# A graph-attention layer with residual norm on one core: factor steps through a PSUM bank, and the norm's last step on ScalarE

**Profiler page.** One profiled execution on the slowest core, in us unless ns is written; L12 is line 12 of the kernel. 1 busy time (PEld: TensorE's weight loads), 2 busy tenths in 40 slices (PEclk: granted clock), 3 DMA queues, 4 the chain that ended last, 5 costly groups with the idle time before them and its releaser, 6 DMA issues.

```text
span 2696.5 us, 57457 instructions
## 1 busy us (share of the span) xinstructions
PE 2585.8 (96%) x23910; PEld 1210.5 (45%) x23910; DVE 2219.1 (82%) x2157; ACT 2235.1 (83%) x2942; POOL 2239.2 (83%) x1064
## 2 busy tenths in 40 slices
PE   7979999999999999999999999999999999999996
PEld 6833333345443543535444454435444454445443
DVE  3377877888889889888888888898898889898886
ACT  2269999889887988889878998879878898789885
POOL 1058888989988898889988899889988899889984
PEclk9999999999999999999999999999999999999998
DMA  5333334434343434434434433433435343333431
GB/s 141 124 67 31 26 25 33 56 26 47 31 72 25 40 33 48 56 28 45 32 40 56 40 34 31 72 30 35 40 40 64 25 43 29 42 31 33 40 33 40
DMA packets 149731, 120.21 MB, mean 45 GB/s; under 512 B 5344, under 2 KB 137696, under 8 KB 149472
## 3 DMA queue, kind: packets, MB, share of 16 engines
q0 software_dynamic: 139776, 83.90, 34.9%
q1 hardware_dynamic: 9696, 32.64, 3.8%
HBM read 300.94 MB, written 16.91 MB: 118 GB/s over the span
## 4 chain that ended last, share of the span: by engine, by line
PE 72%; DVE 11%; ACT 10%; issue 6%; DMA 1%; SPq 0%; DVEq 0%; POOL 0%; ACTq 0%; POOLq 0%
PE psum L822 52%; ACT mask L420 8%; DVE e L701 7%; PE psum L858 5%; PE psum L748 4%; PE psum L841 3%; PE psum L863 3%; PE psum L778 2%; PE psum L784 2%; ACT W L407 1%; DVE z L679 1%; ACT adjT L369 1%; DVE t L624 1%; PE psum L755 0%; PE psum L878 0%
## 5 line engine op out<-in xcount | busy, mean ns | idle before, releaser
L701 DVE SCALAR_TENSOR_TENSOR e<-r,q,psum 128x1024 f32<-128x1024 f32 x1664 | 2014.6, 1273 | 361.1 <-ACT adjT L369 358.3
L420 ACT ACTIVATE mask<-e,negq 128x1024 uint8<-128x1024 f32 x1792 | 1921.6, 1148 | 278.8 <-PE psum L863 278.8
L822 PE MATMUL psum<-e,W 128*32 128x512 f32 x16384 | 2081.1, 595 | 65.5 <-DVE e L701 32.7
L822 PEld LDWEIGHTS psum<-e,W 128*32 128x32 f32 x16384 | 776.5, 110 | 1034.0 <-issue 632.8
L318 POOL TENSOR_SCALAR e<-r,q 128x1024 f32<-128x1024 f32 x384 | 1095.6, 2853 | 116.7 <-PE psum L841 105.6
L328 POOL TENSOR_TENSOR e<-e,adjT 128x1024 f32<-128x1024 f32 x384 | 922.3, 2402 | 31.0 <-ACT adjT L369 7.5
L858 PE MATMUL psum<-mask,wM 128*8 128x512 bf16 (+1 forms) x3584 | 467.4, 379 | 0.0
L282 POOL DMA_DIRECT2D adj<-in_adj x256 | 200.1, 782 | 149.1 <-PE psum L748 143.8
L863 PE MATMUL psum<-adjT,wA 128*30 128x512 fp8e4 x1024 | 270.1, 394 | 0.0
L858 PEld LDWEIGHTS psum<-mask,wM 128*8 128x8 bf16 (+1 forms) x3584 | 161.1, 88 | 164.5 <-issue 98.2
L369 ACT COPY adjT<-psum 128x512 f32<-128x512 f32 x256 | 137.7, 594 | 42.3 <-PE psum L748 42.3
(11 more groups left out here) (91 smaller groups left out, 512.7 us busy)
## 6 DMA issues: line engine op xcount, KB each, us to landing
adj<-in_adj POOLq DMA_DIRECT2D x256, 256.0 KB, 7.0
r<-r_rows SPq DMA_DIRECT2D x7, 2048.0 KB, 10.4
e<-in_x SPq DMA_DIRECT2D x16, 512.0 KB, 3.6
y_rows<-e POOLq DMA_DIRECT2D x16, 512.0 KB, 2.9
z<-y_rows POOLq DMA_DIRECT2D x16, 512.0 KB, 7.9
out<-z SPq DMA_DIRECT2D x16, 512.0 KB, 2.6
z<-in_L_gnn_weight SPq DMA_DIRECT2D x1, 256.0 KB, 2.7
sumT<-in_L_gnn_proj_w SPq DMA_DIRECT2D x1, 256.0 KB, 8.5
```

The costliest lines, as they stand in the source:

```text
L420: nc.scalar.activation(mask[:, S % 2 * H + h, :, 1], e[:, e_slot(S, h), :], ACT.Sign, bias=negq[:, s, h:h + 1]).then_inc(mask_ready, 1)
L701: nc.vector.scalar_tensor_tensor(e[:, e_slot(S, h), :], r[:, c % 2, h, :], q[:, s, h:h + 1], words[:, :, s % I], ALU.max, ALU.mult).then_i ...
L822: ins = nc.tensor.matmul(psum[h * DT:(h + 1) * DT, a * NK + k, :], W[:, s, h, k * DT:(k + 1) * DT], e[:, e_slot(S, h), a * HB:(a + 1) * HB ...
```

**Old kernel.**

- time, median of 3 runs: 2696.55 us (2695.76 to 2698.17)
- the profiled execution: 2698.26 us, span 2696.5 us, granted TensorE clock 0.995
- busy: TensorE / VectorE / ScalarE / GpSimd: 96% / 82% / 83% / 83%
- chain that ended last: PE 72%, DVE 11%, ACT 10%; L701 (scores) 7%, L679 (normalise) 1%
- from the `rstd` step of chunk 0 (L675, 730.9 us) to that of chunk 1 (1042.14 us): 311.2 us
- first scores of two groups with one `turn_back` on TensorE each: 898.04 and 916.85 us: 18.81 us
- L701, a score on VectorE: x1664: 2014.6 us busy; 358.3 us idle before them, ended by ScalarE's copy L369
- L679, normalise on VectorE: x64: 57.4 us busy, mean 907 ns
- L376, ScalarE's copy of 128x256: x64: mean 372 ns

**Computes.**

```python
support = (x @ weight).reshape(-1, H, D).transpose(1, 0, 2)
f1 = einsum('hnd,hd->hn', support, weight_u[..., 0])[:, None, :]
f2 = einsum('hnd,hd->hn', support, weight_v[..., 0])[:, :, None]
masked = leaky_relu(f1 + f2, 0.2) * adj                 # a score of 0 counts as no edge
e = where(masked != 0, exp(masked - rowmax), 0)
attn = e / e.sum(axis=2)                                # 0 where the sum is 0
out = einsum('hnm,hmd->hnd', attn, support)             # heads side by side
out = out + bias + x @ proj_w.T + proj_b
return layernorm(x + out)                               # (v - mean) / sqrt(var + 1e-5)
```

**Modification.** Seven of the small tiles between the steps to the factors (`dm`, `dZ`, `t1`, `den`, `ex`, `dif`, `pos`) become slices of the PSUM bank `TB`, into which a chunk's sums are turned back; four results stay in SBUF, so that a step with two tensor operands has at least one in PSUM. The steps that add two halves become reductions over both halves, and there are 16 steps in place of 17. TensorE waits for the last step before it writes that bank again. The norm's last step leaves VectorE: a new step `shift` makes -mean * rstd, and ScalarE applies Identity with scale and bias to four 128x256 tiles at tile 53 and four at tile 57. The last chunk still normalises on VectorE.

```diff
@@ -99,19 +99,13 @@
         mv = sb("mv", [P, 2 * J, 2], fp32)
         std = sb("std", [P, 2 * J], fp32)
         rstd = sb("rstd", [P, 2 * J], fp32)
+        nmr = sb("nmr", [P, 2 * J], fp32)
         dall = sb("dall", [P, 4 * J, DT], fp32)
-        dm = sb("dm", [P, 4 * J, 4], fp32)
-        dn = sb("dn", [P, 4 * J, H], fp32)
-        dN = sb("dN", [P, 2 * J, H], fp32)
-        dZ = sb("dZ", [P, 2 * J, H], fp32)
+        dN_sb = sb("dN", [P, 2 * J, H], fp32)
         dE = sb("dE", [P, 2 * J, ER], fp32)
-        t1 = sb("t1", [P, H, 2 * J], fp32)
-        t2 = sb("t2", [P, H, 2 * J], fp32)
-        den = sb("den", [P, H, 2 * J], fp32)
-        ex = sb("ex", [P, H, 2 * J], fp32)
-        dif = sb("dif", [P, H, 2 * J], fp32)
-        pos = sb("pos", [P, H, 2 * J], fp32)
-        gtz = sb("gtz", [P, H, 2 * J], fp32)
+        t2_sb = sb("t2", [P, H, 2 * J], fp32)
+        ez_sb = sb("ez", [P, H, 2 * J], fp32)
+        gtz_sb = sb("gtz", [P, H, 2 * J], fp32)
         rden = sb("rden", [P, H, 2 * J], fp32)
 
 
@@ -146,6 +140,16 @@
         psum = ctx.enter_context(nc.psum_tensor("psum", [P, 8, HB], fp32))
         DBANK, TB, XB = 2 * NK, 2 * NK + 1, 2 * NK + 2
         words = psum[:, XB:XB + 2, :].rearrange("p b n -> p (b n)").bitcast(fp8).rearrange("p (n b) -> p n b", b=I)
+
+
+        scratch = psum[:, TB, :]
+        dm = scratch[:, 0:64].rearrange("p (n g) -> p n g", g=4)
+        dZ = scratch[:, 96:128].rearrange("p (m h) -> p m h", h=H)
+        t1 = scratch[:, 160:192].rearrange("p (h m) -> p h m", h=H)
+        den = scratch[:, 224:256].rearrange("p (h m) -> p h m", h=H)
+        ex = scratch[:, 256:288].rearrange("p (h m) -> p h m", h=H)
+        dif = scratch[:, 288:320].rearrange("p (h m) -> p h m", h=H)
+        pos = scratch[:, 320:352].rearrange("p (h m) -> p h m", h=H)
         PIECES = 3
         ROUNDS = 1 + 2 * NK
 
@@ -210,7 +215,7 @@
 
         block = ctx.enter_context(nc.Block())
 
-        DEN_STEPS = 17
+        DEN_STEPS = 16
         NP = len(POOL_TILES)
         made = [(S, h) for S in range(CH * MT) for h in range(H) if h < LAST or S % I not in POOL_TILES]
         place = {k: i for i, k in enumerate(made)}
@@ -465,6 +470,14 @@
                 act.wait_ge(mv_ready, (c + 1) * 2 * J)
                 nc.scalar.activation(std[:, :], mv[:, :, 1], ACT.Sqrt, bias=eps_t[:, 0:1]).then_inc(std_ready, 1)
 
+            def normalise(c, a):
+                act.wait_ge(nmr_ready, c + 1)
+                for j in range(J):
+                    k = a * J + j
+                    ins = nc.scalar.activation(z[:, a, j, :], z[:, a, j, :], ACT.Identity, bias=nmr[:, k:k + 1],
+                                               scale=rstd[:, k:k + 1])
+                ins.then_inc(out_ready, 1)
+
             def rest(c, s):
 
                 if s == 3:
@@ -475,6 +488,9 @@
                             attend(c, i, half)
                 if s == 49:
                     deviation(c)
+                for a in range(2):
+                    if s == 53 + 4 * a:
+                        normalise(c, a)
 
             for c in range(CH):
                 for s in range(MT):
@@ -600,54 +616,52 @@
                     if c:
 
                         dve.wait_ge(turn_taken, c * ROUNDS)
-                    ins = nc.vector.tensor_reduce(dm[:, :, :], dall[:, :, ER:M2].rearrange("p n (g x) -> p n g x", x=PARTS),
+                    ins = nc.vector.tensor_reduce(dm, dall[:, :, ER:M2].rearrange("p n (g x) -> p n g x", x=PARTS),
                                                   AX.X, ALU.add)
                 else:
                     dve.wait_ge(den_part, c * DEN_STEPS + i)
                 if i == 1:
-                    ins = nc.vector.tensor_reduce(dn[:, :, :], dall[:, :, M2:M2 + H * PARTS].rearrange("p n (h x) -> p n h x", x=PARTS),
+                    ins = nc.vector.tensor_reduce(dN_sb[:, :, :], dall[:, :, M2:M2 + H * PARTS].rearrange("p (x m) (h y) -> p m h x y", x=2, y=PARTS),
+                                                  AX.XY, ALU.add)
+                if i == 2:
+                    ins = nc.vector.tensor_reduce(dZ, dall[:, :, M2 + H * PARTS:M2 + AR].rearrange("p (x m) h -> p m h x", x=2),
                                                   AX.X, ALU.add)
-                if i == 2:
-                    ins = nc.vector.tensor_tensor(dN[:, :, :], dn[:, 0:m, :], dn[:, m:2 * m, :], ALU.add)
                 if i == 3:
-                    ins = nc.vector.tensor_tensor(dZ[:, :, :], dall[:, 0:m, M2 + H * PARTS:M2 + AR],
-                                                  dall[:, m:2 * m, M2 + H * PARTS:M2 + AR], ALU.add)
+                    ins = nc.vector.tensor_reduce(dE[:, :, :], dall[:, :, 0:ER].rearrange("p (x m) w -> p m w x", x=2), AX.X, ALU.add)
                 if i == 4:
-                    ins = nc.vector.tensor_tensor(dE[:, :, :], dall[:, 0:m, 0:ER], dall[:, m:2 * m, 0:ER], ALU.add)
+                    for x in range(2):
+                        ins = nc.vector.tensor_tensor(t1.rearrange("p (k x) m -> p x k m", x=2)[:, x, :, :],
+                                                      dm[:, x * m:(x + 1) * m, :].rearrange("p m (k w) -> p w k m", w=2)[:, 0, :, :],
+                                                      rm[:, c, :, :].rearrange("p (k x) m -> p x k m", x=2)[:, x, :, :], ALU.mult)
                 if i == 5:
                     for x in range(2):
-                        ins = nc.vector.tensor_tensor(t1[:, :, :].rearrange("p (k x) m -> p x k m", x=2)[:, x, :, :],
-                                                      dm[:, x * m:(x + 1) * m, :].rearrange("p m (k w) -> p w k m", w=2)[:, 0, :, :],
-                                                      rm[:, c, :, :].rearrange("p (k x) m -> p x k m", x=2)[:, x, :, :], ALU.mult)
-                if i == 6:
-                    for x in range(2):
-                        ins = nc.vector.scalar_tensor_tensor(t2[:, :, :].rearrange("p (k x) m -> p x k m", x=2)[:, x, :, :],
+                        ins = nc.vector.scalar_tensor_tensor(t2_sb[:, :, :].rearrange("p (k x) m -> p x k m", x=2)[:, x, :, :],
                                                              dm[:, x * m:(x + 1) * m, :].rearrange("p m (k w) -> p w k m", w=2)[:, 1, :, :],
                                                              -2.0 ** -(MASK_ONE + Q_UP),
-                                                             dN[:, :, :].rearrange("p m (k x) -> p x k m", x=2)[:, x, :, :],
+                                                             dN_sb[:, :, :].rearrange("p m (k x) -> p x k m", x=2)[:, x, :, :],
                                                              ALU.mult, ALU.add)
+                if i == 6:
+                    ins = nc.vector.tensor_tensor(den, t1, t2_sb[:, :, :], ALU.add)
                 if i == 7:
-                    ins = nc.vector.tensor_tensor(den[:, :, :], t1[:, :, :], t2[:, :, :], ALU.add)
+                    ins = nc.vector.tensor_tensor(den[:, LAST, :], den[:, LAST, :], dE[:, :, 0], ALU.add)
+
                 if i == 8:
-                    ins = nc.vector.tensor_tensor(den[:, LAST, :], den[:, LAST, :], dE[:, :, 0], ALU.add)
-
+                    ins = nc.vector.tensor_tensor(ex, dZ.rearrange("p m h -> p h m"),
+                                                  kz[:, 2, :].unsqueeze(2).to_broadcast([P, H, m]), ALU.mult)
                 if i == 9:
-                    ins = nc.vector.tensor_tensor(ex[:, :, :], dZ[:, :, :].rearrange("p m h -> p h m"),
-                                                  kz[:, 2, :].unsqueeze(2).to_broadcast([P, H, m]), ALU.mult)
+                    ins = nc.vector.tensor_tensor(ex[:, LAST, :], ex[:, LAST, :], dE[:, :, 1], ALU.add)
                 if i == 10:
-                    ins = nc.vector.tensor_tensor(ex[:, LAST, :], ex[:, LAST, :], dE[:, :, 1], ALU.add)
+                    ins = nc.vector.tensor_tensor(ez_sb[:, :, :], ex, nzt[:, c, :, :], ALU.mult)
                 if i == 11:
-                    ins = nc.vector.tensor_tensor(ex[:, :, :], ex[:, :, :], nzt[:, c, :, :], ALU.mult)
+                    ins = nc.vector.tensor_tensor(dif, den, ez_sb[:, :, :], ALU.add)
                 if i == 12:
-                    ins = nc.vector.tensor_tensor(dif[:, :, :], den[:, :, :], ex[:, :, :], ALU.add)
+                    ins = nc.vector.tensor_scalar(pos, dif, 1e-37, None, ALU.max)
                 if i == 13:
-                    ins = nc.vector.tensor_scalar(pos[:, :, :], dif[:, :, :], 1e-37, None, ALU.max)
+                    ins = nc.vector.tensor_scalar(gtz_sb[:, :, :], dif, 0.0, None, ALU.is_gt)
                 if i == 14:
-                    ins = nc.vector.tensor_scalar(gtz[:, :, :], dif[:, :, :], 0.0, None, ALU.is_gt)
+                    ins = nc.vector.reciprocal(dif, pos)
                 if i == 15:
-                    ins = nc.vector.reciprocal(dif[:, :, :], pos[:, :, :])
-                if i == 16:
```

(14 more changed lines are left out.)

**Estimate beforehand.** Groups of four tiles, 18.46 us on TensorE, were taken to bound the kernel. Of 14.1 us excess in a 311.2 us chunk, 13.2 us x 7 chunks = 92 us would go, giving 2604 us, range 2592 to 2634.

**Outcome.** New time over old: 0.9738, so faster.

The changed kernel takes 2626.57 us (median of 4 runs, 2626.03 to 2628.13), the kernel before, run beside it, 2697.36 us: a ratio of 0.9738, 95% interval 0.9721 to 0.9755, or 70.8 us less.

What follows compares the result with a forecast made beforehand.

Steps and rivals of the forecast that it cites:

- What bounds the kernel: Group of four tiles: TensorE works through it in 18.46 us; VectorE work beyond under 1 us of slack adds straight to time.
- Why these steps were slow: Small VectorE steps: slow beside GpSimd only, two t2 2.10 us there, 0.28 in the tail; through PSUM expected at tail durations.
- Normalise goes wholly: Norm's groups: the normalise leaves VectorE entirely, mean 907 ns by the table; `shift` leaves one step, at most some 2 us.
- The passes: ScalarE gets eight passes of about 0.37 us, 1.5 us in each of two groups, which should fit its idle time.
- its way to a slower kernel: Small steps stretch in PSUM too and ScalarE's passes delay the copies, giving back normalise's gain and more: 2705 us; slower 0.03.
- The step `shift`: On VectorE, the one step left with two SBUF operands, at most some 2 us.
- the group's slack of about 1 us: VectorE has under 1 us of slack in a group; what it does beyond that goes straight into the time.
- the 0.9 us left for a chunk: Of a chunk's 14.1 us excess over 297.1 us, 0.9 us was expected to remain, so 13.2 us go.
- The sum: 13.2 us a chunk x 7 chunks = 92 us less, from a chunk taken at 311.2 us.
- The tail stayed as it was: Tail after the chunks: no change in time expected.

**Why the direction and the main mechanism were right and the size was 21 us off.**

**What bounds the kernel: as predicted.** The prediction was that a group of four tiles is the unit, that TensorE needs 18.46 us for it, and that small steps on VectorE beyond about 1 us in a group go straight into the time. The changed kernel's time follows its groups: the three groups with the steps to the factors lasted 19.44 + 22.91 + 21.39 us before and last 18.67 + 18.62 + 18.74 us after, 7.7 us less in each of 7 chunks, 54 us. With the factor steps changed alone the kernel took 2645.58 us, 52.4 us less than the kernel before beside it: some three quarters of the gain.

**Why these steps were slow, the main cause of the gain: as predicted, and shown.** The main cause of the 70.8 us is that VectorE's steps to the factors no longer wait for GpSimd. Most of the slow ones read two operands in SBUF, and beside GpSimd such a step waits until GpSimd's operation lets it in. In the timeline of the kernel before, VectorE's t2 steps (L624) and then its step ex + dE (L638):

```profile
836.13 2.10 DVE L624 SCALAR_TENSOR_TENSOR t<-dm,dN 128x16 f32<-128x16 f32 x2
...
847.81 1.69 DVE L638 TENSOR_TENSOR ex<-ex,dE 128x8 f32<-128x8 f32 x1
```

GpSimd in the same kernel (L328 multiplies two operands in SBUF, L318 takes the maximum of one with scalars):

```profile
835.67 2.40 POOL L328 TENSOR_TENSOR e<-e,adjT 128x1024 f32<-128x1024 f32 x1
...
847.08 2.40 POOL L328 TENSOR_TENSOR e<-e,adjT 128x1024 f32<-128x1024 f32 x1
```

836.13 + 2.10 = 838.23 us is the end of t2, 835.67 + 2.40 = 838.07 that of GpSimd's multiplication; 847.81 + 1.69 = 849.50 stands beside 847.08 + 2.40 = 849.48. With GpSimd at rest, in the tail, two t2 steps took 0.28 us. After the change all steps to the factors take 0.16 to 0.36 us in the chunks too. One tile (t1) put back into SBUF, so that a single step read two operands there, made that step 2.02 us long in place of 0.19, ending within 0.1 us of GpSimd's multiplication, and the kernel 12.8 us slower (2639.34 us); the number and the kind of the steps stayed the same. The Trainium skill, page "SBUF — State Buffer", section "Who interferes with whom", says that a VectorE instruction with two SBUF inputs contends with a GpSimd instruction that reads SBUF, and that the later one blocks. By that rule, the trace agrees, with 2.02 us against 0.19.

The second operand is not the whole of it: in the kernel before, the step `gtz` (L646, a compare with a constant, one tensor in SBUF) took 1.99 us in a chunk, and the normalise (L679, one tensor too) up to 2.10 us. Both ended with GpSimd's multiplication, while a reciprocal of one tensor in SBUF (L675) that ran beside it took the 0.20 us that it takes in the tail. First VectorE, then GpSimd:

```profile
859.04 1.99 DVE L646 TENSOR_SCALAR gtz<-dif 128x32 f32<-128x32 f32 x1
...
1042.14 0.20 DVE L675 RECIPROCAL rstd<-std 128x8 f32<-128x8 f32 x1
...
1070.79 2.10 DVE L679 TENSOR_SCALAR z<-z,mv,rstd 128x256 f32<-128x256 f32 x1
```

```profile
858.58 2.40 POOL L328 TENSOR_TENSOR e<-e,adjT 128x1024 f32<-128x1024 f32 x1
...
1041.17 2.39 POOL L328 TENSOR_TENSOR e<-e,adjT 128x1024 f32<-128x1024 f32 x1
...
1070.33 2.40 POOL L328 TENSOR_TENSOR e<-e,adjT 128x1024 f32<-128x1024 f32 x1
```

859.04 + 1.99 = 861.03 us stands beside 858.58 + 2.40 = 860.98, and 1072.89 beside 1072.73. Both waits went away with the change, the first by reading PSUM (0.18 us), the second by going to ScalarE; neither was tried by itself. By an estimate from these durations, `gtz` makes up at most (1.99 - 0.18) x 7 = 13 of the 52.4 us.

**"Normalise goes wholly": the step that failed.** The prediction counted the whole excess of the norm's two groups as gain, (22.11 - 18.46) + (21.16 - 18.46) = 6.35 us a chunk, because ScalarE's passes were to fit its idle time. The groups fell only to 21.25 and 19.36 us, 2.7 us a chunk; with the norm's step moved alone the kernel took 2681.36 us, 16.6 us less than before. Two terms went wrong:

1. The passes. A pass was put at 0.37 us, from a copy of the same 128x256 shape, so 1.5 us in a group. With scale and bias read per partition it takes 587 ns, four in a row 2.07 us:

```profile
L477 ACT ACTIVATE z<-z,nmr,rstd x56: 582/587/592, 741.7 to 2571.9; 128x256 f32<-128x256 f32 x56
```

   What cost the time was their place. At tiles 53 and 57 ScalarE runs the passes ahead of the last masks and of the copies of the words that VectorE's next group waits for, and that wait was 3.79 and 3.77 us. With the same passes at tiles 55 and 59, behind the copies, it was 2.86 and 2.87 us, the groups fell by 0.9 us each, and the kernel took 2615.39 us, 11.2 us less. So the passes do fit ScalarE's idle time, 2.07 us long as they are, but not in that place. The prediction had named just this delay of the copies as its way to a slower kernel, and put nothing for it into the sum. The Trainium skill, page "ScalarE: Activation LUTs", section "What ACT_TABLE_LOAD costs", gives 186 ns + 0.833 ns an element and about 93 ns for each per-partition operand. By those figures a pass is an estimated 186 + 213 + 186 = 585 ns, and the trace agrees with 587 ns.

2. The step `shift`. The prediction had it keep two operands in SBUF and priced it at no more than 2 us, but no such cost stood in the sum, as though the group's slack of about 1 us and the 0.9 us left for a chunk could hold it. It took 1.97 us, ending at 1030.38 + 1.97 = 1032.35 beside GpSimd's multiplication at 1029.92 + 2.40 = 1032.32. With the passes out of the way, the group still lasted 20.34 us, 1.88 us over 18.46, so it held next to no slack for this step. `shift` comes right behind the first score of a group, where TensorE soon waits for scores. The waits of TensorE's weight loads for scores in that group and in the next one, in the kernel with the passes moved (total, times, longest):

```profile
PEld psum L840 <- DVE e L719: 2.1, 2, 1.1
```

```profile
PEld psum L840 <- DVE e L719: 0.6, 1, 0.6
```

   With 1/std read from PSUM, the step took 0.15 us, the group 18.53 us, and the kernel 2603.26 us.

   That it is the place in the group which leaves no slack was not tried by moving a step, but other groups agree. The step that t1 in SBUF made 1.83 us longer also stood right behind a first score, and its group grew by 1.83 us. In the kernel before, six normalise steps took 5.17 us in the first group of the norm, all behind the fifth score, and that group was 3.65 us over 18.46; in the second two took 2.88 us, the first of them right behind the first score, and that group was 2.70 us over. So the slack of about 1 us was there for steps further back in a group, and not at its start.

**The sum.** 92 us were forecast and 70.8 measured. Of the 13.2 us that a chunk was to lose, 6.35 were the norm's, which left 6.85 for the groups of the factor steps; measured were 2.7 and 7.7. With the passes behind the copies and `shift` through PSUM the kernel is 95.3 us faster than before (ratio 0.9647, 0.9631 to 0.9663): the two terms account for the difference, and both groups of the norm are back at TensorE's own 18.4 to 18.5 us. That it is a little more than 92 us fits the rows: the forecast took a chunk at 311.2 us, the first interval from one `rstd` step to the next, and the interval behind it (1042.14 to 1354.10 us) is 312.0 us long. The tail stayed as it was, as predicted: t2 0.26 us, the last normalise 2.67 us.

**What to carry to other kernels.**

A short step on VectorE that runs far longer beside GpSimd than alone, and ends when GpSimd's operation ends, waits for it; count the operands it reads in SBUF, and put one of two into a PSUM bank that is free at that time. Steps with one tensor in SBUF can wait too, as the compare and the normalise did. Do this for every such step that is left, for a single one right behind the first score of a group cost nearly all of its 1.9 us. Work moved to an engine with idle time costs nothing only at a place in that engine's order where it does not hold up what others are about to wait for: the same four passes cost 0.9 us in a group ahead of the copies and nothing behind them.

**What the runs showed of the hardware.**

How long a two-operand step waits depends on what GpSimd runs. In the kernel before, first VectorE (L611, L613, L630 and L640 add or multiply two operands in SBUF, L679 is the normalise), then GpSimd:

```profile
825.55 0.78 DVE L611 TENSOR_TENSOR dN<-dn 128x32 f32<-128x32 f32 x1
...
827.44 0.18 DVE L613 TENSOR_TENSOR dZ<-dall 128x32 f32<-128x32 f32 x1
...
839.34 0.68 DVE L630 TENSOR_TENSOR den<-t 128x32 f32<-128x32 f32 x1
...
850.61 0.18 DVE L640 TENSOR_TENSOR ex<-ex,nzt 128x32 f32<-128x32 f32 x1
...
1053.44 0.95 DVE L679 TENSOR_SCALAR z<-z,mv,rstd 128x256 f32<-128x256 f32 x1
...
1074.00 0.78 DVE L679 TENSOR_SCALAR z<-z,mv,rstd 128x256 f32<-128x256 f32 x1
```

```profile
825.17 2.84 POOL L318 TENSOR_SCALAR e<-r,q 128x1024 f32<-128x1024 f32 x1
...
838.86 2.84 POOL L318 TENSOR_SCALAR e<-r,q 128x1024 f32<-128x1024 f32 x1 [0.79 <-PE psum L841]
...
849.45 2.84 POOL L318 TENSOR_SCALAR e<-r,q 128x1024 f32<-128x1024 f32 x1
```

```profile
1051.41 2.84 POOL L318 TENSOR_SCALAR e<-r,q 128x1024 f32<-128x1024 f32 x1 [0.78 <-PE psum L841]
...
1073.52 2.84 POOL L318 TENSOR_SCALAR e<-r,q 128x1024 f32<-128x1024 f32 x1 [0.79 <-PE psum L841]
```

Beside GpSimd's maximum (L318, one tensor, 2.84 us) the steps that began 0.38 and 0.48 us after it ended 1.16 us after its start (826.33 and 840.02), and those that began 1.16 and 2.27 us after it (850.61 and 827.44) took 0.18 us and did not wait at all. The normalise, which reads one tensor, does not always wait for the end either: one that began 0.48 us after the maximum ended 1.26 us after its start (1074.78), but one that began 2.03 us after it ended only with it (1053.44 + 0.95 = 1054.39 beside 1051.41 + 2.84 = 1054.25). So "until GpSimd's operation ends" holds for its multiplication of two tensors. Beside its maximum of one, two-operand steps waited only at its beginning, and the normalise at its beginning and again towards its end; why was not tried. The Trainium skill, page "SBUF — State Buffer", section "Who interferes with whom", has the later operation blocked until the first finishes. Beside the maximum the measurement differs, 1.16 us of 2.84, and the measurement decides.
